# Choosing the native form for six probability-times-values products, and moving work in the opening, in the inner quantisation, at the entry of the first grouped attention loop and in the last layernorms

### What is the reference?

```python
x = x + L0_attn(layernorm(x))          # causal attention, 32 heads of 16, with rotary positions
x = x + L0_xattn(layernorm(x), ctx)    # fake-quantised x1 @ fake-quantised x2
x = x + L0_ffn(layernorm(x))           # fake_quant -> silu(gate)*up -> fake_quant -> down
x = x + L1_attn(layernorm(x))          # grouped attention over 512 cached keys + 256 own keys
x = x + L1_xattn(layernorm(x), ctx)    # grouped attention, RMS-normed q and k, 768 keys
x = x + L1_ffn(layernorm(x))           # W x + b, plus gated low-rank experts

def fake_quant(x):                     # of L0_ffn: per token, 8 bits
    scale = jnp.maximum(jnp.max(jnp.abs(x), -1, keepdims=True) / 127, 1e-8)
    return jnp.clip(jnp.round(x / scale), -128, 127) * scale
```

### Which lines change?

It makes three more pairs of first and last groups native in A4 and A5 (listed below), and drops the low and high parts of the values in the last group of A5. It also moves instructions: the zero fills and the low parts of the weights in the opening, the second quantisation (its lower clamp goes as well), the rotation of the first group's cached keys (into free space of another tile), the transposes of three of four tiles of the fourth layernorm (into the last down projection), normalising ahead of the statistics at the end of each grouped attention, and the addition of the last bias.

- A4, first group: pairs 0 and 1 native (was pair 0). A4, last group: pair 4 native.
- A5, last group: pairs 0, 1, 2 and 3 native. A5, first group: as before.

```diff
@@ attention
+        A4.first_whole, A4.last_whole = 2, (4,)
+        A5.first_whole, A5.last_whole = 1, A5.halves
-            return parts(A, g) + (1 if kind == "first" else 0)
+            return parts(A, g) + (A.first_whole if kind == "first" else 0)
-        def whole(kind, p):
-            return kind == "first" and p == 0 or kind == "epi"
+        def whole(kind, A, p):
+            return (kind == "epi" or kind == "first" and p < A.first_whole
+                    or kind == "last" and p in A.last_whole)
-                    if own and A.halves and t == A.vh_step:
+                    if own and A.last_whole != A.halves * (kind == "last") and t == A.vh_step:
                         values_high(g)
@@ drain, at the end of each grouped attention
-                    norm_stats(v, A.next_norm, i)
                     if i >= 1:
                         normalise(v, A.next_norm, i - 1, xn_done)
+                    norm_stats(v, A.next_norm, i)
@@ entry of A4
-            if what == "kv" and i == 0 and eng is nc.vector:
-                for t in range(2):
-                    turn_dve(eng, LN4, t)
-                    normalise(eng, LN4, t + 2, xn_done)
-            elif what == "kv":
-                turn_tiles(eng, LN4, range(2 * i, 2 * i + 2))
+            if what == "kv" and i == 1:
+                turn_tiles(eng, LN4, range(NT - 1, NT))
...
+                        pool.wait_ge(ld_sel, 32 * TOPK)
+                        pool.wait_ge(iq_done, NT)
+                        rotated_keys(A.g0, rotA0, rotB0)
                     A.enter_pool(pool)
                     if not A.normed:
                         split_wq(A.g0, 1)
-                        rotated_keys(A.g0)
                         scaled_keys(A.g0)
@@ PE, last down projection
+                    if t == NT - 1 and i == FC - 3:
+                        for early in range(NT - 1):
+                            turn_pe(pe, LN4, early)
@@ ACT, before A4
-                if n == GN * NT - 2:
+                if n == GN * NT - 3:
                     inner_scaled(0)
...
+            turn_act(act, LN4, range(NT - 1))
@@ DVE, before A4
-                v.tensor_scalar(INTER[:, t, :], INTER[:, t, :], -MAGIC, -128.0, ALU.add, ALU.max)\
-                    .then_inc(iq_c, 1)
-                v.wait_ge(iq_c, t + 1)
-                v.tensor_scalar(IQ[:, t % 2, :], INTER[:, t, :], 127.0, None, ALU.min)\
+                v.tensor_scalar(IQ[:, t % 2, :], INTER[:, t, :], -MAGIC, 127.0, ALU.add, ALU.min)\
                     .then_inc(iq_done, 1)
...
-                    if t == NT - 2:
+                    if t == 1:
                         inner_quantised(0)
...
-            normalise(v, LN4, 0, xn_done)
-            normalise(v, LN4, 1, xn_done)
+            for t in range(NT - 1):
+                normalise(v, LN4, t, xn_done)
+            for t in range(NT - 1):
+                turn_dve(v, LN4, t)
             add_down(NT - 1)
+            normalise(v, LN4, NT - 1, xn_done)
@@ opening
-            for i in range(2):       # four zero fills, ahead of norm_pool(pool, LN1)
-                pool.memset(QP[i] ...); pool.memset(KP[i] ...)
             norm_pool(pool, LN1)
             ...
+            for i in range(2):       # behind POOL's low parts of the weights
+                pool.memset(QP[i] ...); pool.memset(KP[i] ...)
...
+                if t >= 2:           # in DVE's loop over tiles: Wqkvl for k = 2t - 4
+                    v.wait_ge(w0_hi, k + 1)
+                    v.tensor_tensor(Wqkvl[:, k, :], ...)
+                if t == NT - 2:
+                    turn_dve(v, LN1, 0)
@@ DVE, last stage
+            v.wait_ge(ld_wo0, 32)
+            for t in range(NT):      # was behind the gates, ahead of ZTl
+                v.tensor_tensor(X[:, t, :], X[:, t, :], B1[:, :], ALU.add).then_inc(xb, 1)
             v.wait_ge(gt_done, 1)
```

More of the change, by code:

```diff
@@ L389, in build @@
         rotB = sq[:, 256:512].rearrange("p (t d) -> p t d", t=4)
+        rotA0 = WOraw[:, 0, 0:256].rearrange("p (t d) -> p t d", t=4)
+        rotB0 = WOraw[:, 0, 256:512].rearrange("p (t d) -> p t d", t=4)
         r = region(R0)
@@ L482, in build @@
         iq_m = sem("iq_m")
-        iq_c = sem("iq_c")
         gu_done = sem("gu_done")
@@ L488, in build @@
         tok_m = sem("tok_m")
-        tok_c = sem("tok_c")
         iq_s = sem("iq_s")
@@ L605, in enter4_pool @@
             feed_forward_added(pool)
-            pool.wait_ge(ld_sel, 32 * TOPK)
         def enter5_pool(pool):
@@ L622, in build @@
                        2, 6, 2, (14, 2, 4, 10), (9, 11), XTh, XTl, cols4, wk4,
-                       (0, 1, 2, 4, 6), 0, 4)
+                       (0, 1, 2, 4, 6), -1, 4)
         A5 = attention(NKV, True, OwnSems(sem, "a5", True), a["wq2"], a["wkv2"], a["wo2"],
                        12, 12, 4, (12, 1, 4, 8), (7, 9, 10, 10, 11, 12), XCh, XCl, cols5, wk5,
-                       (0, 1, 2, 3), 6 * NKV - 2, 4)
+                       (0, 1, 2, 3), 6 * NKV - 4, 4)
         LN1, LNQ, LNF, LN4, LN5, LN6 = range(6)
@@ L697, in build, with enter4_wo @@
         A5.next_norm, A5.next_hi, A5.next_lo, A5.enter_pool = LN6, last_hi, last_lo, enter5_pool
-        A4.enter_sp, A5.enter_sp = feed_forward_added, lambda sp: None
+        def enter4_wo(sp):
+            feed_forward_added(sp)
+            sp.wait_ge(rot, 6)
+        A4.enter_sp, A5.enter_sp = enter4_wo, lambda sp: None
         def norm_stats(v, stage, t):
@@ L813, in halved @@
                 s = 2 * p + LAG + 1
-                if s % NQT == t and present(kind, -(s // NQT)) and not whole(kind, p):
+                if s % NQT == t and present(kind, -(s // NQT)) and not whole(kind, A, p):
                     step(g - s // NQT, j, p)
@@ L905, in item @@
                     pe.wait_ge(s.v_copied, G + 1)
-                    split = i in A.halves and not whole(kind, i)
+                    split = i in A.halves and not whole(kind, A, i)
                     if split:
@@ L1235, in body @@
                         maxes(g, t)
-                    if own and A.halves and t == A.vh_step + VL_LATER:
+                    if own and A.last_whole != A.halves * (kind == "last") and t == A.vh_step + VL_LATER:
                         values_low(kind, g)
@@ L1280, in split_wkv, with rotated_keys @@
                       WKVl[:, :, :].rearrange("p k n -> p (k n)"), s.wkv_hi, G, s.wkv_split)
-            def rotated_keys(G):
+            def rotated_keys(G, rotA, rotB):
                 wait_alone(o.ktr_done, A.n_ktr * (G - A.g0))
@@ L1364, in body @@
                     if not A.normed and t == 4 and more:
-                        rotated_keys(g + 1)
+                        rotated_keys(g + 1, rotA, rotB)
                     if t in A.wo_steps:
@@ L1555, in _ @@
             pool.memset(onecol[:, :], 1.0).then_inc(consts, 1)
-            for i in range(2):
-                pool.memset(QP[i][:, :, :].bitcast(F32), 0.0).then_inc(consts, 1)
-                pool.memset(KP[i][:, :, :].bitcast(F32), 0.0).then_inc(consts, 1)
             pool.memset(magic[:, :], MAGIC).then_inc(consts, 1)
-            pool.wait_ge(consts, 7)
+            pool.wait_ge(consts, 3)
             norm_pool(pool, LN1)
@@ L1565, in _ @@
                                    ALU.subtract).then_inc(w0_pool, 1)
+            for i in range(2):
+                pool.memset(QP[i][:, :, :].bitcast(F32), 0.0).then_inc(consts, 1)
+                pool.memset(KP[i][:, :, :].bitcast(F32), 0.0).then_inc(consts, 1)
             pool.wait_ge(ld_c, 64)
@@ L1842, in _ @@
                         .then_inc(wd_hi, 1)
-                if n == GN * NT - 2:
+                if n == GN * NT - 3:
                     inner_scaled(0)
             for t in range(NT):
-                if t + 1 < NT:
+                if 1 <= t < NT - 1:
                     inner_scaled(t + 1)
@@ L1854, in _ @@
                     .then_inc(it_act, 1)
+                if t == 0:
+                    inner_scaled(1)
+            turn_act(act, LN4, range(NT - 1))
             attn_act(act, A4)
@@ L2136, in _ @@
                     normalise(v, LN1, t - 1, xn_done)
-            normalise(v, LN1, NT - 1, xn_done)
[L2138 to L2142, removed]
+                if t >= 2:
+                    k = 2 * t - 4
+                    v.wait_ge(w0_hi, k + 1)
+                    v.tensor_tensor(Wqkvl[:, k, :], Wqkvraw[:, k, :], Wqkvh[:, k, :].bitcast(F32),
+                                    ALU.subtract).then_inc(w0_lo, 1)
+                if t == NT - 2:
+                    turn_dve(v, LN1, 0)
+            normalise(v, LN1, NT - 1, xn_done)
             for t in range(1, NT):
@@ L2330, in token_quantised @@
                 v.wait_ge(tok_m, t + 1)
[L2331 to L2334, removed]
+                v.tensor_scalar(XQ[:, t, :], XN[:, t, :], -MAGIC, 127.0, ALU.add, ALU.min)\
                     .then_inc(xn_done, 1)
@@ L2448, in _ @@
                 .then_inc(z_done, 1)
-            v.wait_ge(ld_wo0, 32)
```

(2 more changed lines are left out.)

### What does the profiler show before the change?

The page is one execution under the profiler, slowest core; times in us unless marked ns, Lnnn a source line. Parts: engine busy times, 40 slices in busy tenths (PEclk is TensorE's granted clock), DMA queues, the critical chain, the costliest instruction groups (busy, mean ns, idle before and its releaser), DMA issues.

```text
span 1480.7 us, 26985 instructions
## 1 busy us (share of the span) xinstructions
PE 1387.4 (94%) x8134; PEld 1206.4 (81%) x8134; DVE 1084.8 (73%) x1935; ACT 705.3 (48%) x1398; POOL 858.8 (58%) x871
## 2 busy tenths in 40 slices
PE   6887798789999999999989999999999999999987
PEld 5555697688888888888878888989898989898865
DVE  7687785577878878888875676776767676767764
ACT  4884562454544555454433544444445453544521
POOL 3922362767667676676554674747475565847350
PEclk9999899999999999999999999999999999999998
DMA  4100352487877777787861665564747474656660
GB/s 163 50 1 16 114 188 75 146 267 240 260 229 249 241 242 253 228 269 226 298 201 51 214 207 174 178 213 140 250 127 254 137 243 138 217 158 205 188 211 29
DMA packets 200464, 269.88 MB, mean 182 GB/s; under 512 B 12594, under 2 KB 144050, under 8 KB 199890
## 3 DMA queue, kind: packets, MB, share of 16 engines
q1 hardware_dynamic: 200402, 269.12, 56.7%
HBM read 167.36 MB, written 101.71 MB: 182 GB/s over the span
## 4 chain that ended last, share of the span: by engine, by line
PE 71%; DVE 9%; issue 7%; ACT 5%; POOL 4%; DMA 2%; SPq 0%; POOLq 0%; ACTq 0%; DVEq 0%
PE bank L775 18%; PE bank L776 18%; PE bank L777 18%; PE bank L919 8%; PE bank L2052 3%; PE bank L2079 2%; ACT P L1734 2%; PE bank L884 1%; POOL PR L1324 1%; DMA moved<-PR 1%; POOL WQh L1257 1%; DMA WOraw<-in_wo 1%; DVE negm L1155 1%; PE bank L1961 1%; DVE stats L704 1%
## 5 line engine op out<-in xcount | busy, mean ns | idle before, releaser
L1324 POOL TENSOR_SCALAR PR<-PR,lrec 128x768 f32<-128x768 f32 x256 | 249.5, 975 | 308.8 <-DVE lrec L1160 308.5
L1168 DVE STREAM_TRANSPOSE PT<-PD 128x768 f32<-128x768 f32 x256 | 248.0, 969 | 21.8 <-DMA PD<-moved 19.5
L1039 ACT ACTIVATE PR<-bank,nmx,qsc 128x768 f32<-128x768 f32 x128 | 127.1, 993 | 237.4 <-DVE nmx L1152 218.0
L1043 ACT ACTIVATE PR<-bank,negm 128x768 f32<-128x768 f32 x128 | 115.6, 903 | 193.8 <-DVE negm L1155 185.9
L775 PE MATMUL bank<-KTh,qTh 128*128 128x512 f32 (+1 forms) x512 | 181.0, 354 | 9.3 <-ACT PR L1039 3.6
L776 PE MATMUL bank<-KTl,qTh 128*128 128x512 f32 (+1 forms) x512 | 173.2, 338 | 0.0
L777 PE MATMUL bank<-KTh,qTl 128*128 128x512 f32 (+1 forms) x512 | 172.5, 337 | 0.0
L919 PE MATMUL bank<-PT,V 128*128 128x256 f32 x708 | 166.4, 385 | 2.5 <-issue 2.4
L919 PEld LDWEIGHTS bank<-PT,V 128*128 128x128 f32 x708 | 133.1, 194 | 20.1 <-issue 3.2
L1155 DVE TENSOR_REDUCE negm<-bank 128x1 f32<-128x768 f32 x128 | 120.9, 945 | 25.1 <-PE bank L777 23.0
L1210 DVE TENSOR_TENSOR PTl<-PT,PTh 128x1536 fp32r<-128x1536 f32 x69 | 137.5, 1992 | 0.7 <-ACT PTh L1058 0.3
(11 more groups left out here) (268 smaller groups left out, 3706.9 us busy)
## 6 DMA issues: line engine op xcount, KB each, us to landing
moved<-PR SPq DMA_DIRECT2D x256, 384.0 KB, 3.0
PD<-moved SPq DMA_DIRECT2D x256, 384.0 KB, 3.6
WQraw<-in_wq SPq DMA_DIRECT2D x64, 256.0 KB, 3.8
WOraw<-in_wo SPq DMA_DIRECT2D x64, 256.0 KB, 4.2
WKVraw<-in_wkv SPq DMA_DIRECT2D x16, 512.0 KB, 5.2
GUraw<-in_gu SPq DMA_DIRECT2D x8, 896.0 KB, 5.2
WDraw<-in_wd SPq DMA_DIRECT2D x7, 512.0 KB, 3.3
C2raw<-in_ctx SPq DMA_DIRECT2D x1, 2048.0 KB, 10.9
```

The lines of the kernel that those rows point to most:

```text
L1039: act.activation(dst, src, ACT.Exp, bias=nmx[:, t % 4:t % 4 + 1], scale=qsc[:, h % 2, qt:qt + 1], accum_out=lsum[:, t % 4:t % 4 + 1]).then ...
L1043: act.activation(dst, src, ACT.Exp, bias=negm[:, t % 4:t % 4 + 1], accum_out=lsum[:, t % 4:t % 4 + 1]).then_inc(s.exp_done, 1)
L1168: v.transpose(dst.rearrange("p k (c j) -> p c k j", c=4), PD[:, t % 4, :].rearrange("p (c k i) -> p c k i", c=4, i=32))\
L1324: pool.tensor_scalar(PR[:, t % 4, :], PR[:, t % 4, :], lrec[:, t % 4:t % 4 + 1], 1.0, ALU.mult, ALU.mult).then_inc(s.pn, 1)
```

### How fast was the old version?

| | before |
|---|---|
| median of three runs (lowest, highest) | 1479.53 us (1479.02, 1481.64) |
| time of the profiled execution | 1482.47 us |
| span of the profiled execution | 1480.7 us |
| PE busy | 1387.4 us (94%) |
| DVE busy | 1084.8 us (73%) |
| ACT busy | 705.3 us (48%) |
| POOL busy | 858.8 us (58%) |
| PE's share of the chain that ended last | 71% |

### Did it help?

The edit hardly moved the run time (-0.24%).

| | before | after |
|---|---|---|
| median of 16 runs (lowest, highest) | 1479.91 us (1477.88, 1485.42) | 1478.08 us (1471.09, 1479.88) |
| ratio to before, 95% interval | | 0.9976 (0.9969 to 0.9984) |
| time of the profiled execution | 1482.47 us | 1476.71 us |
| span of the profiled execution | 1480.7 us | 1474.9 us |
| PE, DVE, ACT, POOL busy | 1387.4, 1084.8, 705.3, 858.8 us | 1388.8, 1073.5, 695.6, 851.1 us |

The change makes the kernel 0.24% faster, which is 3.6 us (2.4 to 4.6 by the interval), and not the 10 us that were forecast.

The account below looks back on a forecast made before the run. TensorE has the chain for 71%, but mostly waits where the change acts, so the sum is of waits: 3 + 2 + 2 + 1.5 + 1 + 2 = 11.5 us, less 1.5 us. Forecast 1469.5 us, between 1464 and 1475.5 us.

Parts of the forecast that it names:

- six native products: Three groups of A4 and A5: native products shorten TensorE's waits, forecast at 7 us of the gain.
- A5's last group: TensorE's 5.0 us of waits for two split products mostly return, with 1.5 us of slow clock, less 2.6 us: 3 us.
- I expect most of that back: A5's last group: most of the 5.0 us TensorE waits for two split products is regained.
- The slow clock: A5's last group: about 1.5 us of slow clock following the two waits is regained, counted within the 3 us.
- A4's last group: At A4's end PE waits 3.4 us for pair 4; 2 us come back.
- A4's first group: The group starts on a chain of transpose, PTh and PTl for pair 1; its native form gains 2 us.
- Native products cost TensorE 0.7 us each: A native product holds PE 2.6 us, a split one about 1.9 us; six cost 4 us in all.
- The moves: Moved instructions in the opening, quantisations, entry to A4 and the end: 4.5 us forecast.
- the opening, both quantisations and the entry: Ahead of A4: inner quantisation and the pause before first scores give 1.5 us, opening and token quantisation 1 us.
- The end: Bias additions leave the stretch ahead of ZTl (1.5 us), and the layernorm hands over 0.8 us sooner: 2 us.
- The allowance: Over the whole sum: 1.5 us taken off for gains that meet the next wait.
- The rival that was named: DVE's steps and DRAM round trip pace first and last groups; no wait shortens, 1483 us; chance of slower 0.03.

### Why was the prediction right in its direction and wrong in its size?

The main cause of the measured outcome: the six native products, forecast at 7 us of the gain, are worth nothing measurable (0 us, give or take 2). With them alone the kernel took 1482.51 us beside 1482.19 us (ratio 1.0004, 0.9994 to 1.0014), and with everything but them 1477.62 us (0.9974, 0.9962 to 0.9985), as fast as the whole change (0.9976, 0.9969 to 0.9984). Within that resolution all of the 3.6 us comes from the moved instructions. The waits ahead of split products did go, but the lead so won was lost again inside the same groups, ahead of the next product.

- **A5's last group, forecast 3 us.** The step that failed is "I expect most of that back". The two waits of 5.0 us ahead of split products did go, and at step 13 of the group the changed kernel was 3.9 us further ahead than at step 7. But 2.4 of those 3.9 us were lost by step 15: POOL waited 2.83 us for the transfer of the third output weight, ahead of the scaling of step 11, so TensorE's wait for pair 5 grew from 2.1 to 4.5 us. Behind that wait the granted clock fell (0.71 of full from 1416 to 1426 us), and the pair took 5.3 us against 2.6 elsewhere. At the end of the last product 0.7 us were left. With that weight split one step later, 3.4 us of the lead were kept at step 15 and 4.1 us at the end in the profiled execution. Other traces agree: in three kernels with the products native and the weight in its old place the lead at step 15 is 1.3 to 1.5 us, in two with the weight later 3.4 and 3.5 us. In time the later weight is less clear: 0.9965 (0.9953 to 0.9977), 1.6 us below the changed kernel with overlapping intervals, and with split products 0.9965 beside 0.9974. Before the change POOL waited for the weight too, 1.3 us, so the native products lengthened this wait and did not make it.
- **The slow clock, forecast as 1.5 us to be got back.** It was not got back. The slow stretch behind the first of the two waits did go, but the one behind the wait for pair 5 grew: in the three stretches of 10 us from 1406 us on, the granted clock was 0.83, 1.00 and 0.83 before and 1.00, 0.71 and 0.95 after, so about 3.4 us of full clock are lost in either kernel (an estimate from these values). With overwritten matmuls in the pauses ahead of pair 5 in both attentions, the kernel took 0.9951 of before (0.9935 to 0.9968), and with the later weight as well 0.9941 (0.9927 to 0.9955). So some 5 us in and around these groups, known to about 2.4 us, were held by a queue and a clock; how much of that belongs to the products is open, since no run has both cures with split products. The Trainium skill, TensorE: Matmul & The Clock Gate, section HAM oscillation, describes this pattern: a pause for data between bursts of matmuls lowers the clock, and the next burst starts slow. The traces here agree in these two cases, with 5.3 us behind the pause of 4.5 us and 2.8 us where matmuls filled it; other pauses had no slow stretch behind them (see the last section).
- **A4's last group, forecast 2 us.** The wait of 3.4 us ahead of pair 4 went, and a wait of 2.1 us ahead of pair 5 came; the last maximum was 1.8 us further ahead, and by the first maximum of A5 the lead was 0.3 us smaller than at step 14. Pair 5 took 4.5 us in place of 2.8, with the clock at 0.85. In the traces of the five kernels with this pair native, the stretch from step 14 to A5's first maximum took from 1.4 us less to 1.9 us more than before, as slow stretches fell; the mean is 0. In the two with the moves and this pair split it took 0.9 and 1.6 us more, so the pair may have gained about 1 us there, which two traces do not show.
- **A4's first group, forecast 2 us.** At step 10 the changed kernel was 3.3 us further ahead than at the group's start, and 0.7 us at its end; without the native pair the group gained 0.8 us too. Over the five traces with this pair native, the group's end lay between 0.7 us sooner and 1.6 us later than before, counted from its start. POOL waits there 2.8 and 1.4 us for transfers of weights ahead of its scaling, and it waited 2.8 us for the first of them before the change too. That these waits are what takes the lead back was read from the trace and not tried.
- **Native products cost TensorE 0.7 us each.** Twelve records 0.216 us apart make 2.6 us, as forecast, and 18 matmuls 0.117 us apart make 2.1 us, so the extra cost is 0.5 us: a small miss.
- **The moves, forecast 4.5 us.** They gave 0.9974, or 3.9 us (2.2 to 5.6): right in sum. Ahead of A4, 2.5 us were forecast for the opening, both quantisations and the entry. The changed kernel's trace shows 3.0 us (0.9 us by the start of the gate and up projections' steady run at 182 us, 2.1 us from there), but six traces with the same instructions up to that point lie between 6.4 us sooner and 0.8 us later than before, and their mean is about 2 us better than that of the two traces without the moves. The parts were not as forecast: in the changed kernel's trace the down projection starts 2.1 us sooner and not 1 us, and the pause between it and the first scores falls by 1.2 us and not by 2. The end gave 1.4 us for the forecast 2, in every trace. The opening gave next to nothing: its first projection starts 0.2 us later in the changed kernel and 0.2 us sooner in the mean of the six. There DVE waits 1.6 us for the first high part of the weights, and the normalising of the fourth tile moved from 10.77 to 13.04 us behind the early low parts; it takes 2.03 us (2.02 before) while POOL's subtraction of weights runs beside it, and 0.54 us for the tiles that have no POOL subtraction beside them. The Trainium skill, SBUF — State Buffer, section Who interferes with whom, says that a DVE instruction in a mode with two ports and a GpSimd instruction exclude each other from a shared pair of ports for the whole instruction; the rows agree in kind, as both before and after this one operation was 1.5 us longer beside POOL.
- **The allowance.** 1.5 us were taken off "for gains that meet the next wait"; for the products alone the runs show that all of the 7 us, give or take 2, should have been. The rival that was named (the pace is set by other steps, 1483 us) had the mechanism half right: the waits did shorten, and others grew.

### What carries over to other kernels?

A wait that goes off one engine's chain is worth only what the next queue in line leaves of it: before it is added to a forecast, follow the freed steps to the next thing that an in-order engine waits for, here a weight's transfer ahead of a scaling. Where several groups repeat the same pattern, put work that waits for a transfer behind work that others wait for. A pause of the matrix engine has to be counted with the slow stretch behind it; shortening a pause only moves that cost unless the pause goes, and overwritten matmuls in it are a cheap way to measure how much it is. A single trace of this kernel can be some us off at any point (its first maximum of A4 moved by 7 us between executions of the same instructions), so a stage is compared from a common point inside it, and over several traces.

### What did the runs show of the hardware?

- A pause of 2.1 us ahead of pair 5 in A4 was followed by a slow stretch in the changed kernel (the pair took 4.5 us) and not with the products alone (2.8 us behind 2.2 us): the same pause costs 1.7 us in one execution and none in another. Longer pauses behave alike: ahead of the split pair 4 of A4, 3.4 us in the kernel before and with the products put back were followed by a pair at the full clock (2.4 us), and 3.6 us in the kernel with split products and the later weight by one that took 3.7 us, at a mean granted clock of 0.58. The 16 times of the changed kernel spread over 8.8 us, and their granted clocks from 0.976 to 0.984, the fastest run with the highest clock.
- The 17 overwritten matmuls held TensorE for 4.2 us in a pause of 4.5 us and still left a wait of 1.0 us behind them, so the pair began later than in the changed kernel (1423.2 us against 1421.9 us, from a group that itself began 0.9 us later), but it took 2.8 us and not 5.3, and so ended 2.1 us sooner in its group; the kernel was faster by 3.7 us.
